# A decoder layer on eight cores: epsilon inside the variance statistics, and new instruction orders on every engine

**Profile.** The page is one execution under the profiler, slowest core; times in us unless marked ns, Lnnn a source line. Parts: engine busy times, 40 slices in busy tenths (PEclk is TensorE's granted clock), DMA queues, the critical chain, the costliest instruction groups (busy, mean ns, idle before and its releaser), DMA issues.

```text
span 113.0 us, 3386 instructions; the slowest of 8 cores (112.1 to 113.0 us)
## 1 busy us (share of the span) xinstructions
PE 100.7 (89%) x1419; PEld 82.3 (73%) x1419; DVE 88.2 (78%) x177; ACT 68.0 (60%) x124; POOL 47.4 (42%) x78
## 2 busy tenths in 40 slices
PE   6788999999999989989979898999999998999900
PEld 2267988987678977757968765687655997999800
DVE  4629799989998863899888999796486479648881
ACT  4112984797824867931879958749896455446300
POOL 2563429399810575880249600004060038006730
PEclk9999999999999999999999999999999999999995
DMA  2998970000000008008004400000000000000022
GB/s 73 182 294 286 293 256 16 9 3 6 0 3 9 0 3 273 17 0 268 17 3 131 154 3 0 6 3 3 6 0 0 6 0 0 0 6 0 3 93 93
DMA packets 3647, 7.10 MB, mean 63 GB/s; under 512 B 496, under 2 KB 1584, under 8 KB 3632
## 3 DMA queue, kind: packets, MB, share of 16 engines
q1 hardware_dynamic: 3200, 4.53, 13.2%
q0 software_dynamic: 432, 2.36, 6.4%
HBM read 6.29 MB, written 0.52 MB: 60 GB/s over the span
## 4 chain that ended last, share of the span: by engine, by line
PE 45%; DVE 30%; ACT 7%; DMA 5%; POOL 5%; issue 3%; SPq 1%; POOLq 1%; ACTq 0%
PE psum L509 17%; DVE neg_max L956 12%; DMA probs<-halves_dram 5%; ACT probs L847 4%; PE psum L683 4%; PE psum L747 3%; PE psum L606 3%; PE psum L663 3%; PE psum L518 3%; POOL stack_ck L1118 3%; PE psum L643 2%; DVE bn L1016 2%; PE psum L636 2%; PE psum L761 2%; PE psum L633 2%
## 5 line engine op out<-in xcount | busy, mean ns | idle before, releaser
L956 DVE TENSOR_REDUCE neg_max<-psum 128x6 f32<-128x768 f32 (+1 forms) x32 | 33.5, 1086 | 1.6 <-PE psum L627 1.1
L847 ACT ACTIVATE probs<-psum 128x768 f32<-128x768 f32 (+1 forms) x32 | 27.9, 920 | 4.6 <-PE psum L666 3.7
L1136 POOL TENSOR_SCALAR_AFFINE_SELECT probs<-probs 128x512 f32<-128x512 f32 x16 | 10.5, 670 | 9.3 <-ACT probs L847 9.1
L1118 POOL TENSOR_TENSOR stack_ck<-hidden,stack_q 128x256 fp32r<-128x256 f32 x7 | 5.1, 740 | 14.0 <-ACT stack_q L862 14.0
L509 PE MATMUL psum<-w_whole,o_turned 64*128 64x256 f32 x64 | 10.0, 395 | 0.2 <-DVE neg_max L956 0.2
L1114 POOL TENSOR_TENSOR rstd_x<-spread_x,half 128x1 f32<-128x1 f32 x8 | 4.8, 604 | 11.4 <-DVE spread_x L1018 11.4
L858 ACT ACTIVATE x_in<-psum 128x256 f32<-128x256 f32 x12 | 4.6, 385 | 7.1 <-PE psum L747 3.9
L683 PE MATMUL psum<-probs,values_cv 128*32 128x256 f32 x128 | 8.2, 384 | 0.1
L1098 POOL TENSOR_TENSOR values_cv<-values_cv,b_vo 128x512 f32<-128x512 f32 x2 | 2.6, 1286 | 13.1 <-ACT values_cv L782 13.1
L627 PE MATMUL psum<-stack_ck,stack_q 64*128 64x256 f32 x64 | 7.5, 316 | 0.3 <-ACT stack_q L777 0.2
L998 DVE TENSOR_TENSOR hidden<-x_in,psum 128x256 f32<-128x256 f32 x12 | 4.9, 419 | 3.6 <-ACT x_in L858 3.5
(11 more groups left out here) (142 smaller groups left out, 293.2 us busy)
## 6 DMA issues: line engine op xcount, KB each, us to landing
gate_up<-gate_up_dram POOLq DMA_DIRECT2D x2, 768.0 KB, 5.8
down_w<-down_dram POOLq DMA_DIRECT2D x1, 768.0 KB, 5.2
o_un<-x_turned_dram SPq DMA_DIRECT2D x2, 256.0 KB, 4.4
probs<-halves_dram SPq DMA_DIRECT2D x2, 256.0 KB, 4.7
r<-ctx_turned_dram SPq DMA_DIRECT2D x2, 256.0 KB, 7.2
x<-blocks_dram SPq DMA_DIRECT2D x2, 256.0 KB, 8.6
x_in<-x_dram SPq DMA_DIRECT2D x1, 512.0 KB, 9.7
w_whole<-blocks_dram SPq DMA_DIRECT2D x2, 256.0 KB, 10.3
```

Source lines behind the costliest of these rows:

```text
L847: nc.scalar.activation(probs[:, slot:slot + 2, 0:width], two_banks(step)[:, :, 0:width], ACT.Exp, scale=CROSS_SCALE if what[0] == "c" else ...
L956: nc.vector.tensor_reduce(of_both, two_banks(step)[:, :, 0:(512 if what[0] == "c" else 3 * P)] .rearrange("p i (t k) -> p i t k", t=blocks ...
L1118: nc.gpsimd.tensor_tensor(h_lo[:, n, cols(what)], hidden[:, (HK * what + n) % HRING, :], h_hi[:, n, cols(what)].bitcast(f32), ALU.subtract ...
L1136: nc.gpsimd.affine_select(out=on_diagonal, in_=on_diagonal, compare_op=ALU.is_ge, fill=0.0, base=0, pattern=[[0, 4], [1, P]], channel_mult ...
```

**Timings so far.**

| | us |
|---|---|
| time, median of 3 runs | 114.88 (114.64 to 115.0) |
| profiled execution, its time | 114.7 |
| span of its slowest core (core 2) | 113.0 |
| spans of all cores | 112.1 to 113.0 |
| TensorE busy | 100.7 (89%) |
| VectorE busy | 88.2 (78%) |
| ScalarE busy | 68.0 (60%) |
| GpSimd busy | 47.4 (42%) |

**Computes.**

```python
x = layernorm(x + self_attention(x, w_qkv, w_o))               # 16 heads of 16, causal, scores / 16
x = layernorm(x + cross_attention(x, ctx, Wq, bq, ..., Wo, bo))  # 16 heads, scores * 16 ** -0.5
h = silu(x @ wg.T) * (x @ wu.T)                                # 768 hidden, int weights / 127
x = layernorm(x + h @ wd.T)

def layernorm(x, eps=1e-05):
    m, v = mean(x), var(x)
    return (x - m) / sqrt(v + eps)
```

**Change tried.** Two things change in the arithmetic steps. The buffer of the statistics gets three more columns per tile, a third group of (count 0, mean 0, squared deviations D * EPS), written once at the start; bn_aggr over all nine columns then gives the variance plus epsilon, and the addition behind it goes, together with the wait between the two. bn_aggr now signals GpSimd itself.

```diff
-        bn = sb("bn", [P, QT, 6])
+        bn = sb("bn", [P, QT, 9])
...
-        spread = {name: sb("spread_" + name, [P, TT]) for name in ("x1", "x2", "y")}
...
                     for t in (ident_between, causal, ident, one_row):
                         nc.vector.memset(t[:], 0.0)
+                    nc.vector.memset(bn[:, :, 6:8], 0.0)
+                    nc.vector.memset(bn[:, :, 8:9], D * EPS)
                     nc.vector.memset(half[:], -0.5).then_inc(sem["constants_dve"], 1)
...
-                    own(nc.vector.bn_stats(bn[:, n, :], rows[:, t, :]))
-                    own(nc.vector.bn_aggr(norms[which][:, t, :], bn[:, n, :]))
-                    nc.vector.tensor_scalar(spread[which][:, t:t + 1], norms[which][:, t, 1:2], EPS, None, ALU.add).then_inc(sem["spread"], 1)
+                    own(nc.vector.bn_stats(bn[:, n, 0:6], rows[:, t, :]))
+                    nc.vector.bn_aggr(norms[which][:, t, :], bn[:, n, :]).then_inc(sem["spread"], 1)
...
-                    nc.gpsimd.tensor_tensor(rstds[which][:, t:t + 1], spread[which][:, t:t + 1], half[:], ALU.pow).then_inc(sem["rstd"], 1)
+                    nc.gpsimd.tensor_tensor(rstds[which][:, t:t + 1], norms[which][:, t, 1:2], half[:], ALU.pow).then_inc(sem["rstd"], 1)
```

All five lists are laid anew: the order of the steps, the PSUM banks, and for some steps the engine. The beginnings, and the parts on which more is said below (the old line first, the new one behind it; the rest of the lists is reordered in the same manner):

```diff
 pe
-        project.s0.0@01 project2.s0.0 project.s0.1@23 project2.s0.1 stack.sq0.0@45 project.s1.0@67 stack.sk0.0@01
+        project.s0.0@01 project2.s0.0 project.s0.1@23 project2.s0.1 project.s1.0@45 stack.sk0.0@67 stack.sq0.0@01
...
 act
-        round.sk0.0 round.sq1.0 project.s0.0.1 stack.sq0.1 round.sv.0 stack.sk0.0 project.s1.0 stack.sq0.2.3
-        stack.sk0.3.2 stack.sq1.0.1 maxima.s0.0 project.s1.1 stack.sk1.0.1 exps.s0.0 value.sv.0 maxima.s0.1
-        exps.s0.1.2.3.4.5.6.7 stack.sk1.3.2 maxima.s1.0 turn.s0.0.1 exps.s1.0.1.2 maxima.s1.1 exps.s1.3
+        round.x0.0 project.s0.0 round.sv.0 project.s0.1 stack.sk0.0 stack.sq0.0 project.s1.0 stack.sq0.2.3
+        stack.sk0.2.3 stack.sq1.0.1 round.cq.0 maxima.s0.0 project.s1.1 stack.sk1.1.0 round.ctx0.0 exps.s0.0
+        value.sv.0 maxima.s0.1 exps.s0.1.2.3.4 round.ck.0 exps.s0.5.6.7 stack.sq1.2.3 unweigh.s0.1 maxima.s1.0
...
 dve
-        const.clear.0.1 round.x0.0 roundlo.x0.0 round.sq0.0 roundlo.sk0.0 round.sk1.0 roundlo.sq1.0 roundlo.sk1.0
-        round.x1.0 project.s0.0 roundlo.x1.0 const.copies.0 stack.sq0.0 project.s0.1 stack.sk0.1 project.s1.0
+        const.clear.0 roundlo.x0.0 round.sq0.0 round.sk0.0 roundlo.sk0.0 const.clear.1 round.sq1.0 round.sk1.0
+        roundlo.sk1.0 round.x1.0 roundlo.x1.0 project.s0.0 const.copies.0 project.s0.1 stack.sk0.1 stack.sq0.1
...
-        roundlo.cv.0 unweigh.s0.0 roundlo.ck.0 stack.sq1.2 normalise.s0.0 stack.sq1.3 gather.s1.0 unweigh.s0.1
+        scores.s1.0.1.2.3 unweigh.s0.0 stack.sk1.2 roundlo.ck.0 stack.sk1.3 gather.s1.0 normalise.s0.0 scores.s1.4
...
-        norm.c1.1 up.0.2.3 norm.c1.0 up.0.4 transpose.x2.3.2 splitlo.0.4 up.0.5 splitlo.0.3 up.1.0.1 splitlo.0.5
-        up.1.2 splitlo.1.0 up.1.3 down.0.0 stats.y0.0 up.1.4.5 stats.y0.1 splitlo.1.5 norm.y0.1.0 down.1.0
-        stats.y1.1.0 norm.y1.1.0
+        turn.c1.0 up.0.1.0.2 splitlo.0.1 output.c1.0 stats.c1.1.0 norm.c1.1 up.0.3 norm.c1.0 up.0.4 splitlo.0.4
+        transpose.x2.2.3 up.0.5 splitlo.0.5 up.1.0 down.0.0 splitlo.1.0 up.1.1 stats.y0.0 up.1.2 stats.y0.1 up.1.3
+        splitlo.1.2 up.1.4.5 splitlo.1.4.5 norm.y0.1.0 down.1.0 stats.y1.0.1 norm.y1.0.1
 pool
-        const.select.0 ones.cv.0 roundlo.sq0.0 const.mask.0 round.ck.0 roundlo.sv.0 round.cq.0 round.cv.0 round.ctx1.0
-        roundlo.ctx1.0 roundlo.cq.0 exps.s0.0 ones.sv.0 exps.s0.1.2.3 round.ctx0.0 exps.s0.4.5.6.7 roundlo.ctx0.0
+        ones.cv.0 const.select.0 roundlo.sq0.0 roundlo.sq1.0 const.mask.0 ones.sv.0 roundlo.sv.0 round.ctx1.0
+        round.cv.0 roundlo.cv.0 exps.s0.0 roundlo.cq.0 exps.s0.1.2.3 roundlo.ctx0.0 exps.s0.4.5.6.7 roundlo.ctx1.0
...
-        splitlo.0.0 stats.c1.1.0 splitlo.0.1.2 splitlo.1.2.1.3 stats.y0.0 splitlo.1.4 stats.y0.1 stats.y1.1.0
+        splitlo.0.0 stats.c1.1.0 splitlo.0.2.3 splitlo.1.1 stats.y0.1 splitlo.1.3 stats.y0.0 stats.y1.0.1
```

More of the change, by code:

```diff
@@ L77 @@
-        chunk.1.3@45 down.0.4 chunk2.1.3 chunk.1.4@01 down.0.5 chunk.1.5@67 chunk2.1.4.5 down.1.0@45 down.1.1.2.3.4.5
+        project.s0.0@01 project2.s0.0 project.s0.1@23 project2.s0.1 project.s1.0@45 stack.sk0.0@67 stack.sq0.0@01
+        project2.s1.0 stack.sq0.1@23 scores.s0.0@67 stack.sk0.1@01 scores.s0.1@45 scores.s0.2@23 stack.sq1.0@67
+        scores.s0.3@01 project.s1.1@45 scores.s0.4@23 scores.s0.5@67 maxima.s0.0@01 project2.s1.1 stack.sk1.0@01
+        scores.s0.6@23 value.sv.0@67 scores.s0.7@45 exps.s0.0@01 value2.sv.0 scores.s1.0@23 maxima.s0.1@45
@@ new lines @@
+        exps.s0.1@01 scores.s1.1@67 exps.s0.2@45 exps.s0.3@23 scores.s1.2@01 scores.s1.3@67 exps.s0.4@45 exps.s0.5@23
+        weigh.s0.0@0 weigh.s0.1 exps.s0.6@45 exps.s0.7@67 stack.sk1.1@12 stack.sq1.1@03 normalise.s0.0@45 weigh.s0.2@6
+        weigh.s0.3 scores.s1.4@01 maxima.s1.0@23 turn.s0.0@45 normalise.s0.1@67 scores.s1.5@23 output.s0.0@45
+        scores.s1.6@01 turn.s0.1@67 output.s0.1 scores.s1.7@23 output.s0.2 exps.s1.0@67 output.s0.3 exps.s1.1@01
+        value.sv.1@23 exps.s1.2@67 maxima.s1.1@45 exps.s1.3@01 value2.sv.1 project.ck0.0@67 transpose.x1.1@45
@@ new lines @@
+        transpose.x1.0@01 project2.ck0.0 exps.s1.4@23 project.cq0.0@45 exps.s1.5@01 project2.cq0.0 weigh.s1.0@2
+        weigh.s1.1 exps.s1.6@67 stack.ck0.0@34 stack.cq0.0@05 exps.s1.7@12 normalise.s1.0@67 weigh.s1.2@3
+        scores.c0.0@12 weigh.s1.3 scores.c0.1@45 turn.s1.0@67 normalise.s1.1@01 output.s1.0@23 scores.c0.2@67
+        scores.c0.3@45 turn.s1.1@01 output.s1.1.2 stack.ck0.1@01 output.s1.3 stack.cq0.1@45 project.ck1.0@67
+        maxima.c0.0@23 project2.ck1.0 scores.c0.4@01 value.cv.0@45 transpose.x1.2@23 transpose.x1.3@67 value2.cv.0
@@ new lines @@
+        exps.c0.0@01 scores.c0.5@67 project.cq1.0@23 exps.c0.1@45 scores.c0.6@01 project2.cq1.0 exps.c0.2@67
+        exps.c0.3@45 scores.c0.7@01 stack.cq1.0@23 stack.ck1.0@45 maxima.c0.1@01 stack.cq1.1@67 stack.ck1.1@23
+        scores.c1.0@45 scores.c1.1@01 weigh.c0.0@6 weigh.c0.1 scores.c1.2@23 exps.c0.4@01 scores.c1.3@45 exps.c0.5@67
+        exps.c0.6@23 normalise.c0.0@01 scores.c1.4@67 maxima.c1.0@45 exps.c0.7@01 scores.c1.5@23 scores.c1.6@45
+        weigh.c0.2@6 weigh.c0.3 scores.c1.7@01 turn.c0.0@45 exps.c1.0@23 normalise.c0.1@67 value.cv.1@45
@@ new lines @@
+        maxima.c1.1@01 exps.c1.1@23 value2.cv.1 output.c0.0@67 turn.c0.1@01 exps.c1.2@23 output.c0.1 exps.c1.3@45
+        output.c0.2 exps.c1.4@01 output.c0.3 exps.c1.5@23 weigh.c1.0@4 exps.c1.6@56 exps.c1.7@01 weigh.c1.1
+        weigh.c1.2@7 transpose.x2.0@23 transpose.x2.1@56 weigh.c1.3 normalise.c1.0@01 chunk.0.0@45 normalise.c1.1@23
+        chunk.0.1@67 turn.c1.0@01 chunk2.0.0 turn.c1.1@23 chunk2.0.1 output.c1.0@01 chunk.0.2@23 output.c1.1
+        chunk2.0.2 output.c1.2 chunk.0.3@67 output.c1.3 chunk.0.4@45 chunk2.0.3 chunk.0.5@23 chunk2.0.4.5 down.0.0@01
@@ L78 @@
+        down.0.1 transpose.x2.2@67 transpose.x2.3@45 down.0.2.3 chunk.1.0@67 down.0.4 chunk2.1.0 chunk.1.1@45 down.0.5
+        chunk.1.2@23 chunk2.1.1 chunk.1.3@67 chunk2.1.2 chunk.1.4@01 chunk2.1.3 chunk.1.5@45 chunk2.1.4.5 down.1.0@23
+        down.1.1.2.3.4.5
 """,
     "act": """
-        round.sk0.0 round.sq1.0 project.s0.0.1 stack.sq0.1 round.sv.0 stack.sk0.0 project.s1.0 stack.sq0.2.3
-        stack.sk0.3.2 stack.sq1.0.1 maxima.s0.0 project.s1.1 stack.sk1.0.1 exps.s0.0 value.sv.0 maxima.s0.1
@@ L87 @@
-        unweigh.c1.1 transpose.x2.0.1 table.silu.0 gate.0.0 split.0.0 gate.0.1.2.3 split.0.1 gate.0.4 split.0.2
-        transpose.x2.3.2 split.0.3.4 gate.0.5 gate.1.0.1 split.0.5 gate.1.2 split.1.0 gate.1.3 split.1.2.1.3
-        gate.1.4.5 split.1.4.5
+        round.x0.0 project.s0.0 round.sv.0 project.s0.1 stack.sk0.0 stack.sq0.0 project.s1.0 stack.sq0.2.3
+        stack.sk0.2.3 stack.sq1.0.1 round.cq.0 maxima.s0.0 project.s1.1 stack.sk1.1.0 round.ctx0.0 exps.s0.0
+        value.sv.0 maxima.s0.1 exps.s0.1.2.3.4 round.ck.0 exps.s0.5.6.7 stack.sq1.2.3 unweigh.s0.1 maxima.s1.0
@@ new lines @@
+        turn.s0.0.1 exps.s1.0.1.2 maxima.s1.1 exps.s1.3 transpose.x1.1.0 raw.ck0.0 exps.s1.4 raw.ck0.1 project.cq0.0.1
+        exps.s1.5.6 stack.ck0.0 exps.s1.7 unweigh.s1.1 turn.s1.0.1 stack.ck0.3.2 stack.cq0.3.2 maxima.c0.0 raw.ck1.0.1
+        transpose.x1.3.2 value.cv.0 exps.c0.0.1 project.cq1.0.1 exps.c0.3.2 stack.cq1.1 stack.ck1.1 maxima.c0.1
+        stack.cq1.3 stack.ck1.2.3 unweigh.c0.0 exps.c0.4.5.6 maxima.c1.0 exps.c0.7 unweigh.c0.1 turn.c0.0 exps.c1.0
+        maxima.c1.1 exps.c1.1 value.cv.1 exps.c1.2.3.4.5.6.7 transpose.x2.0.1 unweigh.c1.1 table.silu.0 turn.c1.1
@@ L90 @@
+        gate.0.0.1.2 split.0.1.0.2 gate.0.3.4 split.0.3 gate.0.5 split.0.4 transpose.x2.2.3 split.0.5 gate.1.0
+        split.1.0 gate.1.1.2 split.1.1 gate.1.3 split.1.2 gate.1.4 split.1.3 gate.1.5 split.1.4.5
 """,
     "dve": """
```

(34 more changed lines are left out.)

**Effect.** Run time went down by 0.96%.

| kernel | median us | ratio to the kernel before, 95% interval |
|---|---|---|
| before | 114.93 (20 runs) | 1 |
| changed | 113.8 (20 runs) | 0.9904 (0.988 to 0.9929) |

The change makes the kernel about 1% faster, 1.1 us. In the profiled execution of the changed kernel one core (6) was disturbed: it took 114.7 us at a granted clock of 0.962, the seven others 110.8 to 111.6 us.

What follows compares the result with a forecast made beforehand. TensorE fills most of the span (100.7 of 113.0 us), so gains come only where it waits or behind its last matmul. 0.3 + 0.5 + 0.2 + 0.1 = 1.1 us, less about 0.1, gives 113.9 us; 8 in 10 between 113.1 and 114.9.

Steps and rivals of the forecast that it cites:

- The end of the span: Behind the last matmul: without the addition and its wait the second tile's power starts earlier, gaining 0.25 to 0.35 us.
- The inner layernorms: Before the transposes of x1 and in the second self and second cross stages: shorter waits for normalised tiles, together 0.5 us.
- Work moved off VectorE: Busy VectorE stretch: cross value weights' subtraction (0.78 us) to GpSimd and one copy of sums to ScalarE, worth 0.2 us.
- The last part: GpSimd's three splits in a row (2.13 us) and the late split before the last matmuls shrink, gaining 0.1 us.
- imperfect orders: Deduction of about 0.1 us from the summed gain of 1.1 us.
- The copy of sums: One copy moved to ScalarE where VectorE is busy 9.74 of 10 us; shares the 0.2 us with the moved subtraction.
- The start: Beginning of the kernel, bound by the arrival of the half weights at 7.8; stays within 0.1 us.
- The rival: ScalarE's three whole roundings before and among the first exponentials delay saturated TensorE by 1.5 us, ending at 115.4; slower 0.10.

**Why the time was right and the split of it was not.**

The forecast was 113.9 us with a range of 113.1 to 114.9; 113.8 us was measured. Its sum was 0.3 us at the end, 0.5 us at the inner layernorms, 0.2 us from work moved off VectorE, 0.1 us in the last part, less 0.1 us for imperfect orders. Two of its terms were too small, one had the wrong sign, and these errors cancelled: that the sum came out is luck as far as these three go.

**Main cause.** The third group of statistics, which takes the addition of epsilon and its wait out of each tile, carries the gain, and by the path more than all of it. With this alone, and all orders as before, the kernel took 113.84 us against 114.8 (ratio 0.993, 0.9892 to 0.9968), and the path behind the start (in one core's trace, from the second gathered minimum of the first self stage to the end of the last normalisation) got 1.63 us shorter, against 1.38 us (88.26 to 86.88) for the whole change. The median span of the cores over all runs says the same: 112.6 us before, 111.05 with the third group alone, 111.3 with the whole change. The new orders without it were slower: 115.91 us, ratio 1.0108 (1.0067 to 1.0149), median span 113.5 us.

**The end of the span: right mechanism, undersized.** The forecast took 0.25 to 0.35 us for the end behind the last down addition, since it counted two additions and one overlap; it went from 3.48 to 2.99 us, 0.49. VectorE's part gave 0.38 us (0.18 from the shorter distance of the two tiles' statistics, 0.17 from the second addition with its wait, 0.03 from the second statistics). The other 0.12 us the forecast did not have: GpSimd's two powers move together. They stood apart as 0.55 and 0.66 us with 0.19 us idle between them, and take 1.08 us as a pair with the third group. (The forecast called the way from the addition's start to the power's "the same again" as 0.21 us; from 108.77 to 109.00 it is 0.23.)

**The inner layernorms: right mechanism, undersized.** The forecast was 0.5 us for three of them. With the third group alone, the orders as before, the stages that hold them became 0.51, 0.21 and 0.40 us shorter, 1.12 us together. TensorE's wait of 0.5 us for the second normalised tile of the first self stage, of which 0.3 was to go, is gone there; with the new orders 0.35 us of it stay. The last of the three stages holds the layernorms of both cross stages and of the first down projection, and what each gave can't be told apart.

**Work moved off VectorE from 26 to 36 us: wrong sign.** The step was that VectorE, busy 9.74 of 10 us there, sets the pace, so that a subtraction of 0.78 us less on it is worth 0.2 us. It was priced from the row of another instruction. The 0.78 us on the chain at 28.40 are the subtraction of the cross key weights, which stays on VectorE; it is on the chain of the changed kernel at 28.66 (0.60 us). The one that moved, of the cross value weights, was not on the chain, which ran over TensorE's products with the values at that time. Core 2 before the change, VectorE's two subtractions and the chain:

```profile
26.80 0.71 DVE L928 TENSOR_TENSOR w_lo<-x,w_hi 128x512 fp32r<-128x512 f32 x1
28.32 0.86 DVE L928 TENSOR_TENSOR w_lo<-o_tok,w_hi 128x512 fp32r<-128x512 f32 x1
...
26.20 1.48 PE psum L683 x32
```

The copy of sums that the forecast counted beside it was on the chain (0.61 us) and did go to ScalarE, but that did not shorten the stage either. VectorE did become freer (8.45 us from 26 to 36 us), and the stage, from the second gathered minimum to the output addition of the first self attention, became longer, 13.96 to 14.33 us. The freed time stood as idle time of VectorE from 26 to 28 us, where it waited 0.81 and 0.41 us for TensorE, and a tiny minimum over blocks, now for longer beside a subtraction of GpSimd of 1.27 us, stood 1.18 us in place of 0.64. With the minimum moved behind two instructions that read PSUM the stage took 14.09 us; with GpSimd's subtraction moved the minimum took 0.15 us and the stage 14.10. So 0.24 of the lost 0.37 us are this collision. The rest goes through TensorE: a subtraction of 1.28 us stands ahead of GpSimd's last masks where a rounding of 0.61 us stood, TensorE waits 0.23 us for the last mask, and the next scores start 0.35 us later; 0.11 us of this are left where VectorE takes the scores. That is read from the traces, not tested by a run of its own. The Trainium skill, "SBUF — State Buffer", section "Who interferes with whom", says that a VectorE instruction with two inputs in SBUF contends with a GpSimd instruction that reads SBUF; it calls the ports they share an exclusive lock, and says that the order of issue decides who is blocked. The trace agrees: the minimum started behind the subtraction and ended 0.03 us behind it, at whichever of two places it stood.

**The last part: right in size.** 0.1 us was forecast for the splits taken from GpSimd; the new orders behind the first cross output, put on top of the third group, shorten the path from the first cross output addition to the last down addition from 26.48 to 26.32 us. GpSimd's three splits in a row (2.13 us) left the chain, and TensorE's last 24 matmuls run without a wait; but the order of the second cross output changed with them, and no run tells the two apart.

**The start: right within what can be told.** It was to stay within 0.1 us; the medians of the cores, 22.22 and 21.95 us at the second gathered minimum of the first self stage, lie inside the spread of kernels that all have the old start (21.91 to 22.22).

**The rival.** ScalarE's added roundings were to cost up to 1.5 us among the first exponentials. ScalarE did 1.5 us more work from 16 to 26 us (7.15 to 8.63), and TensorE stayed busy all of these 10 us; the point at 22 us is reached no later with the new start than with the old. It cost nothing that can be seen there. What did hold TensorE among the exponentials was GpSimd with its masks, by 0.23 us.

**Sum.** The third group gives 1.63 us of path, the new orders up to the output of the first cross stage take 0.49 and those behind it give 0.17: 1.31, against 1.38 us for the whole change, of which the times show 1.1 and the median spans 1.3.

Left open: 0.02 us of the first self stage, and what the stage would take with the masks ahead of GpSimd's subtraction, which no run tried.

**What to carry to other kernels.**

Where a tiny instruction stands between two engines in a chain that is walked several times, taking it out is worth more than its own length: 0.15 us of addition gave up to 0.25 us per tile, since its wait went too and the next engine's pieces closed up. An engine that is 97% busy in a window isn't thereby the one that sets the pace; look where its idle time would land, and see that the instruction that is moved is the one on the chain: two of one line can be told apart by their tiles. When orders are laid anew, change the cost of the instructions first and the orders after: the orders of this kernel are a loss of 0.90 us with the old layernorm and of 0.25 us with the new one.

**What the hardware showed unexpectedly.**

A VectorE minimum of 128x8 elements took 0.15 to 0.17 us by itself and 0.56 to 1.18 us while GpSimd subtracted two SBUF tiles of 128x512, always ending within 0.03 us of GpSimd's end; beside a mask of GpSimd (before, core 0, 36.81 us) it took 0.33 us and ended 0.02 behind it. A pair of VectorE normalisations (128x256, SBUF to SBUF, 0.94 us for both at the end of the span) took 1.89 us across the same subtraction. An aggregation over nine columns costs 0.20 us where one over six costs 0.18, so a constant third group is nearly free.
